# Cross-attention and mixture-of-experts block: queries in three groups, a serial first step, and a new order of early loads

## The diff under test

Queries are made in three groups (batch 0; batches 1 to 3; batches 4 to 7) instead of two halves, and x is loaded in the same groups. The last group's projection moves from the prologue into step 0, and its cutting from VectorE to GpSimd. Step 0 has an order of its own: all of batch 0's scores and contexts, then batch 1's maxima. The bias of the output, which was added to all of x in one instruction among batch 2's maxima, is added batch by batch. In the sync engine's order, the context of batch n+4 comes ahead of the query stack, the stores of the last queries move one step, and the loads of weights come behind both halves of a key stack.

```diff
+        QUERIES = [range(1), range(1, HB), range(HB, B)]
 # loads and stores
+            sp.dma_start(x_all[:, 0, :], x[0]).then_inc(d_x[0], 16)
             sp.dma_start(wkv_sb[:, 0, :, :], wk...).then_inc(d_wkv[0], 16)
             load_ctx(at(0))
-            for first, last in ((0, 96), (96, SQ)):
-                sp.dma_start(x_all[first:last, :, :], ...).then_inc(d_x, 16)
-            sp.dma_start(wkv_sb[:, 1, :, :], wv...).then_inc(d_wkv[1], 16)
             sp.dma_start(wq_sb...); bq_col; bk_col
             load_ctx(at(1))
+            load_x(1)
+            sp.dma_start(wkv_sb[:, 1, :, :], wv...).then_inc(d_wkv[1], 16)
+            load_ctx(at(2))
+            load_x(2)
             ...
             store_k(at(0), 0)
+            stack_k(at(0), 0)
             store_k(at(0), 1)
-            stack_k(at(0), 0)
+            stack_k(at(0), 1)
+            store_k(at(1), 0)
             store_q(0, 0)
-            store_k(at(1), 0)
             store_q(0, 1)
-            stack_k(at(0), 1)
             ...
             def iteration(i, weights):
-                if i.n == 1:
-                    stack_q_parts(1)
                 if i.n + 4 < B:
                     load_ctx(i.plus(4))
+                if i.n == 1:
+                    for m in range(KC):
+                        store_q(1, m)
                 stack_k(i.plus(2), 0)
+                if i.n == 0:
+                    stack_k(i.plus(2), 1)
                 if i.n + 3 < B:
                     for m in range(KC):
                         store_k(i.plus(3), m)
+                if i.n:
+                    stack_k(i.plus(2), 1)
                 if weights is not None:
                     load_weights(weights)
-                stack_k(i.plus(2), 1)
-                if i.n == 0:
-                    for m in range(KC):
-                        store_q(1, m)
+                if i.n == 1:
+                    stack_q_parts(1)
 # GpSimd
+            split_k(at(3))
+            for m in range(KC):
+                cut_query(2, m)
+            split_k(at(4))
 # TensorE, prologue
             ctx_transposes(at(0))
+            xn_transposes(0)
+            for m in range(KC):
+                query(0, m)
             ...
             ctx_transposes(at(1))
-            xn_transposes(0)
+            for n in range(G):
+                select_heads(n)
             project_k(at(1), 0)
+            xn_transposes(1)
             for m in range(KC):
-                query(0, m)
+                query(1, m)
             project_k(at(1), 1)
-            ... (product of bv and wo)
-            xn_transposes(1)
             project_v(at(0))
-            for n in range(G):
-                select_heads(n)
-            ctx_transposes(at(2))
-            for m in range(KC):
-                query(1, m)
             for h in range(H):
                 max_scores(at(0), h, first_max_banks)
+                if h == 0:
+                    ctx_transposes(at(2))
 # TensorE, step 0
-            iteration(at(0), before=False)
+            def first_step():
+                ctx_transposes(at(3))
+                shift_transpose(at(0), 1)
+                for n in range(TC):
+                    scores(at(0), 0, n)
+                for m in range(KC):
+                    project_k(at(3), m)
+                for g in range(1, G):
+                    scores(at(0), g, 0)
+                    context(at(0), g - 1)
+                    scores(at(0), g, 1)
+                    scores(at(0), g, 2)
+                    if g == 1:
+                        xn_transposes(2)
+                for h in range(H):
+                    max_scores(at(1), h, second_max_banks)
+                    if h in (1, 4):
+                        query(2, h // 4)
+                    if h == 7:
+                        bias_product()
+                    if h in (9, 11):
+                        project_v(at(2), [(h - 9) // 2])
+                    if h == H - 2:
+                        shift_transpose(at(1), 0)
+                project_v(at(2), range(2, TC))
 # VectorE, among the maxima of batch b
-                    if h in (3, 6) and b.n == 1:
-                        cut_query(1, h // 3 - 1)
-                    if h == HM and b.n == 2:
-                        link(ve.tensor_tensor(x_all[:, :, :], x_all[:, :, :], out_bias ..., ALU.add))
+                    if h == 5 and before:
+                        add_bias(b.plus(-2))
+                    if h == 7 and b.n == B - 1:
+                        add_bias(b.plus(-1))
+                        add_bias(b)
```

More of the change, by code:

```diff
@@ L276, in xattn_ffn @@
         max_banks += [4 + (h - MID.stop) % 2 for h in range(MID.stop, H)]
-        first_max_banks = [4 + h % 2 for h in range(H)]
-        sel_banks = (0, 1, 2, 0)
-        first_mt_bank, *mt_bank = [b[ONES:ONES + PARTS, 0:HM * SQ // 2].bitcast(BF16) for b in (bank[3], bank[7], bank[0])]
+        first_max_banks = [2 + h % 2 for h in range(H)]
+        second_max_banks = [4 + h % 2 for h in range(H)]
+        first_mt_bank, *mt_bank = [b[ONES:ONES + PARTS, 0:HM * SQ // 2].bitcast(BF16) for b in (bank[1], bank[7], bank[0])]
         g_bank = bank[6:8]
@@ L312, in xattn_ffn @@
         s_iota = sem("iota_ready")
-        d_x = sem("x_in")
+        d_x = [sem(f"x_in{i}") for i in range(3)]
         d_wkv = [sem("wk_in"), sem("wv_in")]
@@ L430, in xattn_ffn @@
         O0 = 2
+        xnT_banks = (0, 2, 6)
+        q_banks = (2, 0, 6)
         block = ctx.enter_context(nc.Block())
@@ L497, in store_q @@
             def store_q(half, m):
-                cols = slice(half * HALF, (half + 1) * HALF)
-                sp.wait_ge(s_qp, KC * half + m + 1)
+                cols = query_cols(half + 1)
+                sp.wait_ge(s_qp, KC * (half + 1) + m + 1)
                 sp.dma_start(q_dram[:, m * P:(m + 1) * P, cols].rearrange("q p t -> p q t"),
@@ L529, in load_weights, with load_x @@
                     sp.dma_start(dst, w.rearrange("(c p) n -> p c n", p=P)).then_inc(d_w[e], 16)
+            def load_x(g):
+                batches = slice(QUERIES[g][0], QUERIES[g][-1] + 1)
+                for first, last in ((0, 96), (96, SQ)):
+                    sp.dma_start(x_all[first:last, batches, :], x[batches, first:last, :].rearrange("b q d -> q b d")
+                                 ).then_inc(d_x[g], 16)
             def store_rows(batches):
@@ L619, in _, with ones_rows @@
             gp.wait_ge(s_gp, 1)
-            for i in range(2):
+            def ones_rows(i):
                 gp.memset(kst[i][ONES:ROWS, :, :].rearrange("r h t -> r (h t)").bitcast(F32), pair_of_ones).then_inc(s_kones, 1)
-            gp.wait_ge(s_kones, 2)
-            gp.memset(qst[1][ONES:ONES + PARTS, :, :].bitcast(F32), 0.0).then_inc(s_noshift, 1)
-            gp.wait_ge(s_noshift, 1)
             def rstd_of(round_, batches):
@@ L629, in rstd_of @@
                 gp.tensor_tensor(rstd[:, cols], var_eps[:, cols], half_neg[0:SQ, cols], ALU.pow).then_inc(s_rstd, 1)
-            gp.wait_ge(s_gp, 1)
[L632 to L643, removed]
+            def cut_query(g, m):
+                cols = query_cols(g)
+                gp.wait_ge(s_qf, KC * g + m + 1)
+                gp.tensor_tensor(qr[:, m, cols], qf[:, m, cols], qp[:, 0, m, cols], ALU.subtract).then_inc(s_qcut, 1)
+                gp.wait_ge(s_qcut, 2 * m + 1)
+                gp.tensor_copy(qp[:, 1, m, cols], qr[:, m, cols]).then_inc(s_qcut, 1)
+                gp.wait_ge(s_qcut, 2 * m + 2)
+                gp.tensor_tensor(qp[:, 2, m, cols], qr[:, m, cols], qp[:, 1, m, cols], ALU.subtract).then_inc(s_qp, 1)
@@ new lines, in numbers @@
+            def numbers():
+                gp.iota(count_i[:, :], pattern=[[1, P]], base=0, channel_multiplier=0).then_inc(s_iota, 1)
+                gp.iota(start_i[:, :, :], pattern=[[0, E], [P, VK]], base=0, channel_multiplier=0).then_inc(s_iota, 1)
+                gp.iota(part_i[:, :], pattern=[[0, 1]], base=0, channel_multiplier=1).then_inc(s_iota, 1)
+                gp.iota(ids_i[:, :, :], pattern=[[-SQ * TOPK, B], [-1, TOPK]], base=IDTOP, channel_multiplier=-TOPK
+                        ).then_inc(s_iota, 1)
+                gp.wait_ge(s_rconst, 1)
+                gp.affine_select(out=earlier[:, :], in_=earlier[:, :], compare_op=ALU.is_gt, fill=0.0, base=0,
+                                 pattern=[[1, SQ]], channel_multiplier=-1).then_inc(s_iota, 1)
@@ new lines, in _, with split_part @@
+            gp.wait_ge(s_gp, 1)
+            ones_rows(0)
+            gp.wait_ge(s_kones, 1)
+            rstd_of(1, QUERIES[0])
+            gp.wait_ge(s_rstd, 1)
+            gp.wait_ge(s_xn, 1)
+            ones_rows(1)
+            gp.wait_ge(s_kones, 2)
+            def split_part(b, m):
+                parts = kp_of(b)
+                n = 2 * (KC * b.n + m) + 1
+                gp.wait_ge(s_k_ev, KC * b.n + m + 1)
+                gp.tensor_tensor(kr[:, m, :], kf[:, m, :], parts[:, m, 0, :], ALU.subtract).then_inc(s_gp, 1)
+                gp.wait_ge(s_gp, n + 1)
```

(197 more changed lines are left out.)

60 lines of the change are left out of this document (28 added, 32 removed).

## The computation

```python
x = x + xattn(layernorm(x), ctx, Wq, bq, Wk, bk, Wv, bv, Wo, bo)   # x: (8, 100, 256), ctx: (8, 361, 256)
x = x + ffn(layernorm(x), router_w, expert_bias, w1, w2, w3, sw1, sw2, sw3)

def xattn(x1, x2, ...):
    Q, K, V = heads(x1 @ Wq + bq), heads(x2 @ Wk + bk), heads(x2 @ Wv + bv)
    attn = softmax(Q @ K.T / sqrt(16))
    return merge(attn @ V) @ Wo + bo

def ffn(x, ...):
    scores = softmax(x @ router_w)
    sel = top_k(scores + expert_bias, 2)
    return swiglu(x, sw1, sw2, sw3) + sum over sel of scores * swiglu(x, w1[e], w2[e], w3[e])
```

## The kernel as it stood

| | |
|---|---|
| median of 3 runs | 304.3 us |
| profiled execution | 303.04 us |
| its span in the profile | 301.3 us |
| mean granted clock of TensorE | 0.919 of full speed |
| busy: PE, DVE, ACT, POOL | 240.0, 202.9, 147.4, 135.8 us |
| chain that ended last: PE, DVE, DMA | 52%, 23%, 9% |

### Its profile

The page is one execution under the profiler, slowest core; times in us unless marked ns, Lnnn a source line. Parts: engine busy times, 40 slices in busy tenths (PEclk is TensorE's granted clock), DMA queues, the critical chain, the costliest instruction groups (busy, mean ns, idle before and its releaser), DMA issues.

```text
span 301.3 us, 6537 instructions
## 1 busy us (share of the span) xinstructions
PE 240.0 (80%) x2314; PEld 188.4 (63%) x2314; DVE 202.9 (67%) x548; ACT 147.4 (49%) x335; POOL 135.8 (45%) x142
## 2 busy tenths in 40 slices
PE   1489977779779999998878797866599896999950
PEld 1369756567567777876665574544388675777730
DVE  7766583775936778677987789688736443455586
ACT  5267644538439576675637445553125333445410
POOL 8483240601762308557051469250664575564400
PEclk9999995899989999999999959589779997999995
DMA  6936999677998987849488120400131221331045
GB/s 176 231 90 166 230 134 215 154 205 169 131 188 191 207 198 152 204 94 251 99 205 249 53 84 2 118 14 0 38 102 39 72 93 34 87 73 42 1 152 175
DMA packets 32625, 38.55 MB, mean 128 GB/s; under 512 B 4373, under 2 KB 28961, under 8 KB 32594
## 3 DMA queue, kind: packets, MB, share of 16 engines
q1 hardware_dynamic: 30674, 33.87, 49.5%
q0 software_dynamic: 1920, 4.27, 5.2%
HBM read 29.17 MB, written 9.94 MB: 130 GB/s over the span
## 4 chain that ended last, share of the span: by engine, by line
PE 52%; DVE 23%; DMA 9%; issue 5%; ACT 3%; SPq 3%; another core or an unknown queue 3%; POOL 0%; POOLq 0%; DVEq 0%; ACTq 0%
PE bank L1331 11%; DVE negm L1460 6%; PE bank L971 6%; PE bank L1005 5%; DMA cx<-in_ctx_dram 4%; PE bank L994 4%; PE bank L1023 3%; PE bank L1354 3%; PE bank L1032 3%; DMA bk_col<-in_L_xattn_bk_dram 2%; PE bank L1055 2%; PE bank L1314 2%; PE bank L1013 2%; DMA q_parts<-qp 2%
## 5 line engine op out<-in xcount | busy, mean ns | idle before, releaser
L1460 DVE TENSOR_REDUCE negm<-bank 100x1 f32<-100x361 f32 x128 | 63.7, 528 | 34.7 <-PE bank L1005 34.4
L781 ACT ACTIVATE probs<-bank 128x400 f32<-128x400 f32 (+1 forms) x96 | 45.5, 509 | 28.7 <-PE bank L1023 27.8
L1005 PE MATMUL bank<-kst,qst 115*100 115x361 bf16 x128 | 37.4, 331 | 9.2 <-DVE negm L1460 7.1
L649 POOL TENSOR_TENSOR kr<-kf,kp 128x362 f32<-128x362 f32 x14 | 12.6, 901 | 52.4 <-ACT kp L756 52.3
L1023 PE MATMUL bank<-qst,kst 115*128 115x100 bf16 (+1 forms) x384 | 33.5, 218 | 3.0 <-ACT qst L772 2.9
L1331 PE MATMUL bank<-w_experts,xTb 128*128 x120 | 34.1, 422 | 1.5 <-DVE xTb L1710 0.7
L1023 PEld LDWEIGHTS bank<-qst,kst 115*128 115x128 bf16 (+1 forms) x384 | 26.6, 114 | 10.7 <-ACT qst L772 4.1
L711 POOL DMA_INDIRECT expert_rows<-yr,row_out x20 | 20.1, 1007 | 25.7 <-DVE yr L1718 22.0
L705 POOL DMA_INDIRECT xg<-xn_rows,row_in x20 | 21.8, 1089 | 18.7 <-DVE row_in L1691 12.9
L821 ACT ACTIVATE sil<-bank 128x256 f32<-128x256 f32 (+1 forms) x28 | 10.8, 386 | 33.5 <-PE bank L1331 27.8
L1698 DVE TENSOR_TENSOR hid<-bank,sil 128x256 f32<-128x256 f32 (+1 forms) x28 | 11.8, 422 | 22.6 <-ACT sil L821 16.6
(11 more groups left out here) (190 smaller groups left out, 488.4 us busy)
## 6 DMA issues: line engine op xcount, KB each, us to landing
kst<-k_parts SPq DMA_DIRECT2D x32, 271.5 KB, 4.6
w_experts_raw<-in_L_ffn_w_dram SPq DMA_DIRECT2D x24, 256.0 KB, 5.0
k_parts<-kp SPq DMA_DIRECT2D x14, 271.5 KB, 6.4
cx<-in_ctx_dram SPq DMA_DIRECT2D x8, 256.0 KB, 5.9
yb<-expert_rows SPq DMA_DIRECT2D x8, 200.0 KB
kst<-k_parts SPq DMA_DIRECT2D x16, 90.5 KB, 5.9
qst<-q_parts SPq DMA_DIRECT2D x7, 200.0 KB, 7.8
q_parts<-qp SPq DMA_DIRECT2D x4, 300.0 KB, 4.5
```

Source lines behind the costliest of these rows:

```text
L781: act.activation(probs[g % 2][0:rows, c, :], s_bank[c][0:rows, 0:GQ], ACT.Exp, scale=SCALE).then_inc(s_exp, 1)
L1005: pe.matmul(bank[banks[h]][0:SQ, 0:SK], queries(b, 0, ROWS, h), kst[b.odd][0:ROWS, h, 0:SK], start=True, stop=True).then_inc(s_m_mm, 1)
L1460: ve.tensor_reduce(negm[:, h:h + 1, 0], bank[banks[h]][0:SQ, 0:SK], AX_X, ALU.max, negate=True).then_inc(s_m_rd, 1)
```

## On the chip

New time over old: 1.0192, so slower.

The change made the kernel slower: 309.89 us (median of 10 runs, 307.08 to 311.42) against 303.89 us before. The ratio is 1.0192, with a 95% interval of 1.015 to 1.0233. The forecast was 297.5 us.

A forecast was written before the change was run, and what follows sets the result against it. The prediction took the first 90 us as what the change acts on, with TensorE nearly always busy from step 2. Terms -4.5 + 2 - 3.8 = -6.3, with a little more from three smaller waits, gave 297.5 us, range 292 to 303.

The forecast's parts named there:

- The first maximum 4 to 5 us earlier: Prologue: loading only batch 0 of x early and moving projection work out brings batch 0's first maximum 4 to 5 us earlier.
- the key stack would then be the limit: Prologue: after that gain, the store and reload of the key stack becomes the limit; no size given.
- Step 0 longer by 2 us net: Step 0: exponentials and maxima one after the other, about 6 us more, against about 4 us off VectorE.
- The sum: Whole kernel: -4.5 (first maximum) + 2 (step 0) - 3.8 (step 1) = -6.3 us, a little more from three smaller waits.
- Two chunks of queries off VectorE, about 4 us: Between batch 1's maxima: GpSimd takes over cutting the second half's queries, 2.3 us for one of two chunks on VectorE.
- Step 1 shorter by 3.8 us: Step 1: splitting the bias addition by batch and putting the context load first removes TensorE waits of 1.90 and 1.88 us.
- carried to the end: From step 2 on: TensorE is busy nearly all the time, so what is won earlier is kept; no separate size.
- The outcome named for the other side, 306 us: Serial step 0 costs its full 6 us, key stack returns the prologue's remaining gain; later steps 2 us late; slower: 0.10.

## Review

### Why the prediction was wrong

The main cause of the loss, 303.89 to 309.89 us, is the serial order of step 0. In that step ScalarE evacuates batch 3's keys ahead of nine of batch 0's twelve exponentials, and this evacuation has to wait for batch 2's key parts to leave the same buffer for DRAM: their store lands at 54 us before and after. Before, TensorE and VectorE took batch 1's maxima from 49.5 us on while ScalarE waited; now the maxima stand behind all of batch 0's scores, which stand behind the wait, and the first comes at 62.0 us.

Three runs show it. Putting the overlap back took the kernel from 309.9 to 302.9 us, and its ratio to the kernel before from 1.019 to 0.998; the loads of the change were kept, and the last queries were evacuated one group of exponentials earlier, since a first try in which the last maxima had to wait for them gained nothing (309.2 us). Putting the serial order alone into the kernel before made that slower by 1.4% (0.4% to 2.4%; medians 302.6 and 309.0 us). And leaving the order serial but giving batch 3's keys a free buffer, so that their evacuation does not wait for the store, gave 301.5 us, 0.994 of before. In the changed kernel the loss is gone when either of the two goes, the serial order or the wait. What the serial order costs by itself without the wait is not shown.

Point by point:

- The first maximum 4 to 5 us earlier: right in kind, and larger, 6.6 us (34.08 to 27.46 us). That the key stack would then be the limit there was not borne out: TensorE ran straight from the values' projection into the first maximum.
- Step 0 longer by 2 us net, 6 us for exponentials and maxima in a row less 4 us of VectorE's work: this is the step that failed. Step 0 grew by 13.8 us, from 23.32 to 37.14 us. The sum took it that step 0 would begin its work when TensorE got there, and did not ask what the work of step 0 waits for. Of the 13.8 us, 5.5 are the earlier start, lost because the store lands when it did; 0.3 the landing itself; and 8.1 the longer way from the end of ScalarE's wait to step 1 (21.6 us against 13.5), as all sixteen maxima were still to be done. The nine exponentials left after the wait took from 56.1 to 62.9 us, and the maxima came behind them. So the stretch behind the wait alone grew by 8.1 us, where the sum had 6 less 4.
- Two chunks of queries off VectorE, about 4 us: they did move to GpSimd (0.94 + 0.52 + 0.94 us for a chunk), but VectorE had idled for 15.49 us just before those maxima, for want of scores, so its load was not what set the length of step 0. No run shows what the move is worth by itself.
- Step 1 shorter by 3.8 us: right, 4.9 us (21.72 to 16.81 us). But 1.0 us of it comes back in step 2 (17.85 us against 16.88), where TensorE stands for 1.02 us. There the context load that opens step 3 now stands right behind the read-back of the last queries in the sync engine's order, so that the collision which the change took out of step 1 is met again one step later (sync engine first, then TensorE's weight loads). All five traces with the new order of loads have this wait, 1.20 to 2.69 us long; the two with the old order do not have it there:

```profile
92.75 3.37 SPq L516 DMA_DIRECT2D qst<-q_parts  x7
96.16 0.53 SPq L483 DMA_DIRECT2D cx<-in_ctx_dram  x1
```

```profile
110.50 0.64 PEld L1014 LDWEIGHTS bank<-ident,cx 128*128 128x128 f32 x6 [1.20 <-DMA cx<-in_ctx_dram]
```

- That the gain of the prologue is "carried to the end" held only for TensorE's own work. The stacks of batch 1 come through DRAM, and the sync engine issued the read-back of the queries at 34.4 us as it had before (34.3 us); in its new order the query stores stand behind a second key stack and are held until 28.4 us. With the query stores put ahead of that stack, and nothing else changed, the landing of batch 2's key store came at 51.3 us instead of 54.3 and the kernel took 304.1 us, 0.998 of before. How much of those 5.8 us is this landing is open: the traced execution shows 2.6 us at the start of step 1.
- The outcome named for the other side, 306 us, was half right: the serial step 0 was the cause, at a higher price, but the transfer that took the prologue's gain back was batch 2's key store, not the key stack in the prologue.

With the wait filled or gone the kernel stands at 0.994 to 0.998 of before. So the rest of the change is worth at most some two or three us, not the six that were summed: even with the overlap back TensorE waits 6.53 us for batch 1's key stack, and the first of batch 1's maxima comes at 48.0 us instead of 49.5. Of the 6.6 us won at batch 0's first maximum 1.5 were left there.

### What to carry to other kernels

Before work is moved out from between two tasks of an in-order engine, look at what the second task waits for: the moved work may have been filling a wait that costs nothing only as long as it is filled. A wait on a transfer is a point in time, not a length; if everything ahead of it gets faster and the transfer does not start earlier, the wait grows by the same amount. So follow each gain to the next transfer that has to land, and check when its issue, and the queue ahead of it, move.

### What the runs showed of the hardware

The read-back of the queries, in runs of 600 bytes (300 columns of bf16), kept the DMA engines full at half the rate of a later stretch. Stretches of the kernel after (the last three columns are granted clock, DMA share, GB/s):

```profile
40.00:43.00 3.00, 1.61 (x20) 1.21 (x17) 2.71 (x12) 2.34 (x5) 1.62 (x3) 0.71 1.21 121
43.00:46.00 3.00, 3.00 (x11) 3.00 (x11) 3.00 (x3) 0.00 (x0) 2.92 (x3) 0.50 1.12 162
...
49.00:52.00 3.00, 0.00 (x0) 0.00 (x0) 0.00 (x0) 0.00 (x0) 0.00 (x0) 0.91 1.01 243
52.00:54.50 2.50, 0.00 (x0) 0.00 (x0) 0.00 (x0) 0.24 (x1) 0.00 (x0) 0.50 0.73 184
```

It moved 121 GB/s at a full share from 40 to 43 us, and 243 GB/s at a full share from 49 to 52 us. Whether the length of the runs is the reason was not tried, and one stretch speaks against it as the only one: from 43 to 46 us 200 packets moved 0.49 MB, 2.4 KB each on average, at a full share and still only 162 GB/s. The Trainium skill (DMA: Bandwidth & Descriptors, Specifications) gives 512 bytes as the smallest transfer at line rate; this trace has runs above that at half of another stretch's rate.

The clock fell in the wait as well. While TensorE stood still for 7.59 us the granted clock fell to 0.50, the 1.2 GHz level, and the eight transposes after it took 1.60 us; with the overlap back the same eight took 0.85 us at 55.82 us. The clock was at 0.50 from 43 to 46 us too, where TensorE was busy all of the time, after four short waits between 38 and 42.7 us: the twelve matmuls of batch 3's keys took 3.96 us there, and 2.22 us in the run with the free buffer. The Trainium skill (TensorE: Matmul & The Clock Gate, Part 1) says that the throttled state is the default and that activity releases it; the first stretch agrees; in the second the clock stayed at 0.50 for 3 us in which the engine was busy.
